# A pairwise bilinear tower: more units in the batch form, and one list of work for all engines

## The edit

- `BATCH_Q` has 12 pairs in place of 7: a chunk has 76 duos (38 quads) and 48 batch units.
- One list, `ORDER`, gives all engines their order. A transpose of one or two pairs, and that of the batch rows, is a unit in the ring `y_ps`; VectorE copies it out. Only the tower uses the bank that was `side_ps`, and its matmuls are placed one at a time between groups of units.
- The third bank of sums holds 6 quads only; the batch rows of four pairs and the dense inputs are added into it by `mix`, with a matmul by the identity.
- VectorE sums a part of the batch units by `tensor_reduce` (every fourth in the first chunk, every sixth later); ScalarE sums the others, a few columns at a time.
- `special` is filled by 4 DMAs on SyncE's queue in place of 4 copies on ScalarE.
- Rings: rows 3 to 4, products 6 to 4, batch products 3 to 4.

```diff
-ROW_RING = 3
+ROW_RING = 4
 XT_RING = 22
 Y_RING = 3
-PRODUCT_RING = 6
-BATCH_RING = 3
+PRODUCT_RING = 4
+BATCH_RING = 4
 Z_RING = 4
 SPECIALS = PAIRS // 4
-BATCH_Q = (4, 6, 8, 9, 10, 12, 13)
+BATCH_Q = tuple(range(KEPT, PAIRS))
+MIXED = 4
+SPECIAL_BEHIND = {5: 0, 8: 1, 12: 2}
+BURST = 4
+WAITS = 8
+GRAIN = 4
+FILL = 3
+LAYERS_FROM = 3
+SECOND = (0, 2)
+AHEAD = 6
+TURN_AT = {6: 0, 8: 2, 10: 4, 12: 7, 14: 10}
...
+def first_chunk():
+    steps, turned, done, quads, ahead, duos, batches = [], 0, 0, 0, 0, [], []
+    queue = list(DUO)
+    for q in range(PAIRS):
+        if turned <= q:
+            steps.append(("turn", 0, (q,)))
+            turned = q + 1
+        while queue and top_pair(queue[0]) <= q:
+            duos.append(queue.pop(0))
+        if q in BATCH_Q:
+            batches += [("batch", 0, q, t) for t in range(CHUNK_TILES[0])]
+        while duos or batches:
+            if q >= WAITS and q < PAIRS - 1 and len(duos) < BURST and len(batches) < BURST:
+                break
+            burst = min(len(duos), BURST - done % 2)
+            steps += [("duo", 0, a) for a in range(done, done + burst)]
+            done += burst
+            del duos[:burst]
+            if q + 1 >= WAITS and q < PAIRS - 1 and len(duos) < BURST and turned == q + 1:
+                steps.append(("turn", 0, (q + 1,)))
+                turned = q + 2
+            if q == PAIRS - 1 and len(duos) < 3 * BURST and ahead < AHEAD:
+                steps.append(("turn", 1, (ahead, ahead + 1)))
+                ahead += 2
+            steps += batches[:FILL]
+            del batches[:FILL]
+            for quad in range(quads, done // 2):
+                if quad == (Z_BANKS - 1) * Z_QUADS:
+                    steps.append(("mix", 0))
+                steps.append(("sum", 0, quad))
+            quads = done // 2
+    return steps
+def later_chunk(c, layers):
+    steps, turned, batches = [], set(range(AHEAD)), []
+    queue = list(BATCH_Q)
+    bursts, last = DUOS // BURST, c == CHUNKS - 1
+    ends = bursts - 2 if last else bursts
+    total = len(BATCH_Q) * CHUNK_TILES[c] + len(TURN_AT) + (1 if last else 1 + AHEAD // 2)
+    placed = 0
+    for b in range(bursts):
+        steps += [("duo", c, a) for a in range(b * BURST, b * BURST + BURST)]
+        fill = [("turn", c, (q, q + 1)) for q in TURN_AT if TURN_AT[q] == b]
+        turned.update(q for turn in fill for q in turn[2])
+        if b == 2:
+            fill.append(("turn_batch", c - 1))
+        if not last and b >= bursts - AHEAD // 2:
+            first = AHEAD - 2 * (bursts - b)
+            fill.append(("turn", c + 1, (first, first + 1)))
+        if last and b == bursts - 1:
+            fill.append(("turn_batch", c))
+        placed += len(fill)
+        while batches and placed < total * (b + 1) // ends:
+            fill.append(batches.pop(0))
             placed += 1
...
+        if b == LAYERS_FROM:
+            layers += [("layer", c - 1) + piece for piece in LAYERS]
+        steps += layers[:1]
+        del layers[:1]
+        steps += fill
+        while queue and queue[0] in turned:
+            q = queue.pop(0)
+            batches += [("batch", c, q, t) for t in range(CHUNK_TILES[c])]
+        if layers and (last or b % 5 in SECOND):
+            steps += layers[:1]
+            del layers[:1]
+        for quad in range(2 * b, 2 * b + 2):
+            if quad == (Z_BANKS - 1) * Z_QUADS:
+                steps.append(("mix", c))
+            steps.append(("sum", c, quad))
+    assert not batches
+    return steps
+def work_order():
+    order, layers = first_chunk(), []
+    for c in range(1, CHUNKS):
+        order += later_chunk(c, layers)
+    assert not layers
+    return order
+ORDER = work_order()
...
+DVE_SUMS = {unit for n, unit in enumerate(BATCH) if n % (6 if unit[1] else 4) == 1}
...
+                        pool.wait_ge(unit_done, UNIT_OF[BATCH[last_batch(c - 2, BATCH_Q)]] + 1)
+                    elif q >= KEPT + ROW_RING:
+                        pool.wait_ge(unit_ready, TURN_OF[c, q - ROW_RING] + 1)
+                    elif q >= KEPT and c:
+                        pool.wait_ge(unit_ready, TURN_OF[c - 1, q - ROW_RING + PAIRS - KEPT] + 1)
...
+            def place_dense(c):
+                for m in range(4):
+                    tiles, first = CHUNK_TILES[c], tile_of(c, 0)
+                    sp.dma_start(z_batch[:, 0:tiles, 0, 32 * m + 32 - 4:32 * m + 32],
+                                 dense[:, first:first + tiles, 4 * m:4 * m + 4]).then_inc(dense_landed, 16)
+            def place_special(c, u):
+                n = c * SPECIALS + u
+                if n:
+                    before = ("duo", (n - 1) // SPECIALS, DUO.index(("special", (n - 1) % SPECIALS, None)))
+                    sp.wait_ge(unit_done, UNIT_OF[before] + 1)
+                sp.wait_ge(unit_done, TURN_OF[c, 4 * u + 3] + 1)
+                low, high = slice(0, E), slice(E, P)
+                sp.dma_start(special[low, 1, 0:width(c)], x_of(c, 4 * u)[low, :]).then_inc(special_landed, 16)
+                sp.dma_start(special[high, 1, 0:width(c)], x_of(c, 4 * u + 1)[low, :]).then_inc(special_landed, 16)
+                sp.dma_start(special[high, 0, 0:width(c)], x_of(c, 4 * u + 2)[high, :]).then_inc(special_landed, 16)
+                sp.dma_start(special[low, 0, 0:width(c)], x_of(c, 4 * u + 3)[high, :]).then_inc(special_landed, 16)
...
+            def turn(y, c, pairs):
+                for n, q in enumerate(pairs):
+                    if q < KEPT:
+                        pe.wait_ge(kept_landed[q], landings(c))
+                    else:
+                        uses, own = (PAIRS - KEPT) // ROW_RING, (q - KEPT) // ROW_RING + 1
+                        before = uses * landings(c - 1) if c else 0
+                        pe.wait_ge(rows_landed[(q - KEPT) % ROW_RING], before + own * 2 * CHUNK_TILES[c] * 16)
+                    for t in range(CHUNK_TILES[c]):
+                        last = nc.tensor.transpose(y[:, n, t * P:(t + 1) * P],
+                                                   rows_of(c, q, t).rearrange("p h e -> p (h e)"), identity[:])
+                last.then_inc(unit_ready, 1)
+            def wait_for_batches(c, blocks):
+                upto = last_batch(c, blocks)
+                pe.wait_ge(batch_summed["scalar"], batches_summed("scalar", upto))
+                if batches_summed("vector", upto):
+                    pe.wait_ge(batch_summed["vector"], batches_summed("vector", upto))
+            def turn_batch(y, c):
+                wait_for_batches(c, BATCH_Q)
+                for t in range(CHUNK_TILES[c]):
+                    last = nc.tensor.transpose(y[:, 0, t * P:(t + 1) * P], z_batch[:, t, 1, :], identity[:])
+                last.then_inc(unit_ready, 1)
+            def mix(c):
                 pe.wait_ge(bank_kept, (c + 1) * Z_BANKS - 1)
...
+                wait_for_batches(c, BATCH_Q[:MIXED])
+                pe.wait_ge(dense_landed, (c + 1) * 4 * 16)
+                pe.wait_ge(z_cleared, 1)
+                for t in range(CHUNK_TILES[c]):
+                    last = nc.tensor.matmul(sum_ps[:, t * P:(t + 1) * P], z_batch[:, t, 0, :], identity[:],
+                                            start=(t == 0), stop=False)
+                last.then_inc(mixed, 1)
...
+            def layer(c, l, n, kb):
+                if kb == 0 and group(c, l, n):
+                    pe.wait_ge(layer_kept, group(c, l, n))
+                if l == 1:
+                    if n == 0 and kb == 0 and c == 0:
+                        pe.wait_ge(weights_landed, 5 * 16)
+                    if n == 0 and kb < Z_BANKS:
+                        pe.wait_ge(bank_kept, c * Z_BANKS + kb + 1)
+                    elif n == 0:
+                        pe.wait_ge(unit_done, UNIT_OF["turn_batch", c] + 1)
+                    last = nc.tensor.matmul(layer_ps[:, 0:width(c)], w1_sb[:, kb, n * P:n * P + P], z_of(c, kb),
+                                            start=(kb == 0), stop=(kb == 3))
+                elif l == 2:
+                    last = nc.tensor.matmul(layer_ps[:, 0:width(c)], w2_sb[:, kb, n * P:n * P + P], h1_sb[:, kb, 0:width(c)],
+                                            start=(kb == 0), stop=(kb == 3))
+                else:
+                    last = nc.tensor.matmul(layer_ps[out_row(c):out_row(c) + 32, 0:width(c)], w3_sb[:, kb, :], h2_sb[:, kb, 0:width(c)],
+                                            start=(kb == 0), stop=(kb == 1))
+                if kb == 3 or l == 3 and kb == 1:
+                    last.then_inc(layer_ready, 1)
...
+            def sum_pair(unit, column):
+                n = BATCH_OF[unit]
+                if column == 0:
+                    act.wait_ge(unit_done, UNIT_OF[unit] + 1)
+                    if unit[1] and unit[2:] == (BATCH_Q[0], 0):
+                        act.wait_ge(mixed, unit[1])
+                    if unit[1] and unit[2:] == (BATCH_Q[MIXED], 0):
```

(178 more changed lines are left out.)

362 lines of the change are left out of this document (126 added, 236 removed).

## What the kernel has to compute

```python
# B=2048 samples, F=32 fields, E=64, all float32
e = stack([tbl_f[ids[:, f]] for f in range(32)], axis=1)         # (2048, 32, 64), 512 row gathers of 128
row, col = triu_indices(32, k=1)                                 # 496 pairs of fields
z = einsum('bpe,fpe,bpf->bp', e[:, row], kernel, e[:, col])      # one 64x64 matrix a pair
h = concatenate([z, dense_ctx], axis=1)                          # 496 + 16 = 512
h = maximum(h @ W_top1 + b_top1, 0)                              # 512 -> 512
h = maximum(h @ W_top2 + b_top2, 0)                              # 512 -> 256
y = h @ W_top3                                                   # 256 -> 1
```

## The kernel as it stood

| what | value |
|---|---|
| median of 3 runs | 1187.01 us (1183.21 to 1187.1) |
| the profiled execution's own time, and its span | 1185.47 us, 1183.6 us |
| TensorE matmul busy | 859.7 us (73%) |
| VectorE busy | 576.3 us (49%) |
| ScalarE busy | 558.7 us (47%) |
| GpSimd busy | 485.1 us (41%) |
| granted TensorE clock, mean | 0.864 |
| chain that ended last: TensorE / another core or an unknown queue / issue | 57% / 21% / 10% |

### One profiled run, no edit

One profiled execution on the slowest core, in us unless ns is written; L12 is line 12 of the kernel. 1 busy time (PEld: TensorE's weight loads), 2 busy tenths in 40 slices (PEclk: granted clock), 3 DMA queues, 4 the chain that ended last, 5 costly groups with the idle time before them and its releaser, 6 DMA issues.

```text
span 1183.6 us, 13664 instructions
## 1 busy us (share of the span) xinstructions
PE 859.7 (73%) x4064; PEld 291.9 (25%) x4064; DVE 576.3 (49%) x499; ACT 558.7 (47%) x3757; POOL 485.1 (41%) x518
## 2 busy tenths in 40 slices
PE   0325868318888798904798888970588879898999
PEld 0102222102233233301233222320122323333333
DVE  0113556216764466603576445550367545567880
ACT  0014657306542575712573257660456236576851
POOL 7736652753125544273421536347322353522000
PEclk9757889758998899955999879995789989999999
DMA  9101100110001000010000001001000000100000
GB/s 351 37 13 21 25 19 10 24 21 11 9 9 19 19 16 18 11 26 14 16 9 8 18 14 22 16 14 27 14 10 10 14 20 13 20 10 10 1 2 0
DMA packets 21890, 27.82 MB, mean 24 GB/s; under 512 B 11060, under 2 KB 11316, under 8 KB 21688
## 3 DMA queue, kind: packets, MB, share of 16 engines
q0 software_dynamic: 16384, 16.81, 7.2%
q1 hardware_dynamic: 5432, 10.14, 2.4%
HBM read 26.91 MB, written 0.01 MB: 23 GB/s over the span
## 4 chain that ended last, share of the span: by engine, by line
PE 57%; another core or an unknown queue 21%; issue 10%; DVE 6%; ACT 5%; DVEq 0%; ACTq 0%
PE y_ps L395 23%; PE sum_ps L421 13%; PE y_ps L407 8%; DVE products L577 5%; PE side_ps L330 4%; ACT batch_products L529 3%; PE side_ps L311 3%; PE side_ps L337 2%; DVE batch_products L577 2%; PE y_ps L399 1%; PE y_ps L354 1%; PE y_ps L409 1%; PE y_ps L396 1%; ACT xt L454 1%
## 5 line engine op out<-in xcount | busy, mean ns | idle before, releaser
L577 DVE TENSOR_TENSOR products<-y_ps,xt 128x1024 f32<-128x1024 f32 x368 | 432.5, 1219 | 536.8 <-remote 243.5
L273 POOL DMA_INDIRECT rows<-tbl_dram,idx x384 | 363.2, 946 | 551.7 <-PE side_ps L311 430.4
L395 PE MATMUL y_ps<-xt,kernel_sb 64*128 64x512 f32 x736 | 394.4, 659 | 255.2 <-issue 119.3
L529 ACT ACTIVATE batch_products<-batch_products 128x64 f32<-128x64 f32 x1792 | 431.6, 247 | 225.8 <-DVE batch_products L577 173.0
L396 PE MATMUL y_ps<-xt,kernel_sb 64*128 64x512 f32 x736 | 394.7, 659 | 0.0
L529 ACT ACTIVATION_READ_ACCUMULATOR batch_products<-batch_products 128x1 f32 x1792 | 346.2, 193 | 43.8 <-issue 43.8
L395 PEld LDWEIGHTS y_ps<-xt,kernel_sb 64*128 64x128 f32 x736 | 129.9, 196 | 463.5 <-issue 255.5
L421 PE MATMUL sum_ps<-products,selector 128*32 128x512 f32 x1536 | 202.4, 634 | 14.9 <-DVE products L577 8.8
L577 DVE TENSOR_TENSOR batch_products<-y_ps,kept_rows 128x1024 f32<-128x1024 f32 x112 | 136.4, 1218 | 35.5 <-remote 23.5
L407 PE MATMUL y_ps<-kernel_sb,xt 64*128 64x512 f32 x224 | 132.2, 673 | 15.4 <-issue 10.3
L273 POOL DMA_INDIRECT kept_rows<-tbl_dram,idx x128 | 121.2, 947 | 40.3 <-issue 38.7
(11 more groups left out here) (45 smaller groups left out, 264.8 us busy)
## 6 DMA issues: line engine op xcount, KB each, us to landing
kernel_sb<-pair_kernel_dram SPq DMA_DIRECT2D x15, 512.0 KB, 4.9
rows<-tbl_dram,idx POOLq DMA_INDIRECT x384
kept_rows<-tbl_dram,idx POOLq DMA_INDIRECT x128
w_sb<-w_dram SPq DMA_DIRECT2D x1, 1024.0 KB
w_sb<-w_dram SPq DMA_DIRECT2D x1, 512.0 KB
kernel_sb<-pair_kernel_dram SPq DMA_DIRECT2D x1, 256.0 KB, 3.4
idx<-ids_dram SPq DMA_DIRECT2D x1, 192.0 KB
z_batch<-dense_dram SPq DMA_DIRECT2D x4, 32.0 KB
```

Source lines behind the costliest of these rows:

```text
L273: pool.indirect_dma_start(rows_of(c, q, t)[:, h, :], None, tables[j], bass.IndirectOffsetOnAxis(ap=idx[:, c, t, j:j + 1], axis=0)).then_in ...
L395: nc.tensor.matmul(y[:, 0, :], kernel_sb[low, d, :], x_of(c, q)[low, :], start=True, stop=True)
L529: last = nc.scalar.activation(product, product, ACT.Copy, accum_out=z_batch[:, t, column:column + 1])
L577: nc.vector.tensor_tensor(into, y[:], by, ALU.mult).then_inc(unit_multiplied, 1)
```

## Timing with the edit

The edit cost 9.5% of the run time.

The changed kernel takes 1300.1 us (median of 9 runs, 1291.51 to 1303.19), the kernel before 1186.18 us (10 runs, 1183.1 to 1188.6). The ratio is 1.0955, 95% interval 1.0931 to 1.098: it is slower by 9.6%, and 1300.1 us lies far above the predicted range.

What follows compares the result with a forecast made beforehand. It took TensorE to set the pace wherever its instructions arrive, the rest being mostly stalls beside gathers. Sum: 1187 - 33 (TensorE work) - 15 (transposes in the ring) + 10 (gathers) to 1149 us, range 1090 to 1205.

Steps and rivals of the forecast that it cites:

- the term for the gathers: GpSimd's gathers: longer opening run costs about 10 us, later runs of 16 and 48 maybe another 10; sum counted +10.
- over 100 us of standstills: Gather bursts in the kernel before: three, each stalling the engines about 35 us, cost over 100 us.
- The strongest way to slower: 48 gathers in a row lengthen three stalls by 15 to 20 us, runs of 16 stop TensorE: 1215 us; slower 0.22.
- The work that goes: TensorE: sums lose 42 us, units moved to batch form give 9 us back, so work falls by 33 us.
- this work lies on the path: TensorE: nearly all of the 33 us taken away is on the path outside the stalls.
- transposes in the ring give 10 to 20 us more: Transposes in the three-deep ring stop taking turns on one side bank: may give 10 to 20 us, 15 in the sum.
- ScalarE fits: ScalarE: 156 of 192 batches, 16 sums each at about 0.24 us, 600 us, copies lost; it has room.
- late delivery of instructions: All engines beside gathers: waits with no named cause, about 35 us a burst, read as instruction delivery held up.

## Afterwards

### Why the prediction was wrong

**The main cause.** The change made the kernel slower by 9.6% because it bunches the row gathers. Transposes by two pairs free two row slots at once, and with one more slot GpSimd issues 16 gathers in a row, and 32 or 48 where a group meets the next one or the kept rows; while a run of gathers lasts longer than about eight, all other engines nearly stop: 20 us deep in such runs of the changed kernel hold 4.16 and 6.36 us of matmuls (400 to 420 and 500 to 520 us). The same bunching put into the old kernel, with its order and sums kept, took 1295.84 us against 1172.92 us, a ratio of 1.1038. (It has five product slots in place of six; behind its last gather TensorE is busy 89.97 of 90 us, so the slots don't hold it up.) The changed kernel with some waits added on GpSimd that break up the longest runs took 1191.93 us against 1170.36 us, a ratio of 1.0168. So 92 of the 112 us lost go away with the bunching alone. Which part the pairs have in it and which the fourth row slot was not measured. The four kernels line up by the number of gathers that come behind the eighth of their run, of 336 issued after the first 300 us:

| kernel | gathers behind the eighth of a run | ratio to the kernel before |
|---|---|---|
| before | 104 | 1 |
| changed, gathers paced | 110 | 1.0168 |
| changed | 200 | 1.0955 |
| before, gathers in sixteens | 200 | 1.1038 |

The 90 gathers more between the second and third line cost 92 us, about 1 us each, and the 96 more between the first and last line 122 us, about 1.3 us each: close to the 1.25 us from one gather to the next. The count isn't all of it: with gathers as dear as in the kernel before, the paced kernel would take about 906.8 + 254.8 = 1161.6 us (the changed kernel with the gathers of the last three chunks left out, and what these cost the old one), and it took 1191.93.

**The step that failed: the term for the gathers.** The prediction gave 10 us for a longer opening run and another 10 us for runs of 16 and 48 in later chunks, and its sum counted only one of the two. With the gathers of the last three chunks left out, the old kernel took 915.53 us in place of 1170.36, and the changed one 906.82 us in place of an estimated 1282.1 (its ratio of 1.0955 carried to the chip of these runs); so those 384 gathers cost 254.8 us before, where the prediction had read over 100 us of standstills, and 375.3 us after: 120.5 us more in place of about 10. The strongest way to slower had the right mechanism, and a chance of 0.22 for its side, but 1215 us: it added 15 to 20 us for each of three runs of 48, and had no price of its own for a run of 16. Two runs of 48 came, and they weren't the worst of it; what is new are twelve runs of 16, where there were five. Windows of the kernel before, 60 us over a run of 40, 25 us from the first gather of two runs of 16, and 20 us with a run of eight (start and end, length, busy us of TensorE's matmuls and weight loads, VectorE, ScalarE and GpSimd with their instructions, clock, DMA share, GB/s):

```profile
500.00:560.00 60.00, 15.73 (x62) 4.72 (x56) 8.50 (x9) 9.60 (x70) 34.59 (x37) 0.57 0.10 20
358.23:383.23 25.00, 20.75 (x94) 7.45 (x92) 10.49 (x9) 3.56 (x6) 15.14 (x16) 0.86 0.12 23
387.80:412.80 25.00, 18.09 (x74) 6.24 (x68) 8.50 (x8) 14.71 (x83) 15.12 (x16) 0.80 0.11 22
560.00:580.00 20.00, 16.11 (x82) 5.62 (x80) 12.67 (x11) 12.50 (x97) 7.41 (x9) 0.91 0.08 15
```

The same of the changed kernel, over a run of 48 and two of its runs of 16:

```profile
480.00:540.00 60.00, 18.75 (x44) 4.50 (x44) 8.10 (x7) 7.54 (x36) 38.76 (x41) 0.57 0.12 23
436.69:461.69 25.00, 13.99 (x52) 4.04 (x52) 9.55 (x9) 9.29 (x68) 15.14 (x16) 0.77 0.11 21
921.21:946.21 25.00, 12.57 (x50) 3.50 (x48) 7.91 (x8) 8.34 (x63) 15.14 (x16) 0.71 0.19 43
```

The 25 us from the first gather of a run of 16 hold 12.57 to 19.29 us of matmuls in the changed kernel (mean of twelve 14.6), and 18.09 to 20.77 in the old one (mean of five 19.4). So the trace of the kernel before would have priced a run of 16 at about half of what it then cost; a trial with its gathers bunched would have told. Why its own five runs were cheaper was not tested; eight matmuls of the tower ran in each of them.

**The work that goes: right, and a little smaller.** 33 us less of TensorE work was forecast. Without the later gathers the matmuls were busy 773.9 us against 800.4: 26.5 us. The sums themselves fell by 41.1 us (202.4 to 161.3), against 42 counted.

**That this work lies on the path: right. That transposes in the ring give 10 to 20 us more: not seen.** Without the later gathers TensorE is busy 198.34 of 200 us between 300 and 500 us in the old kernel and 198.58 in the changed one: there work that goes shortens the kernel, and a better order can win nothing. But the changed kernel does 8.8, 7.5 and 3.6 us less of matmuls in the first three stretches of 100 us, about 20 us in all, so that only 8.7 us of the 26.5 are left at the end. Its opening run has 64 gathers in place of 56, about 10 us more, as forecast; where the rest of these 20 us comes from was not taken apart.

**ScalarE fits: right for its busy time, too simple for the rest.** It is busy 661.5 of 1297.3 us. But within runs of gathers one of its sums starts 2.8 us after the other in place of 0.24 us, and with 14 of 16 sums left out the changed kernel took 1233.44 us in a single run, 49 us under the estimate for the whole one. More sums on ScalarE cost time beside the gathers, some of it in the opening already; this may be what is left over the kernel before once the gathers are paced, but that remainder was not taken apart.

**What the clock adds.** The changed kernel's matmuls are busy 874.4 us at a mean clock of 0.813, and with paced gathers 829.5 us at 0.881, with the same 3776 matmuls. After a standstill the clock is at 0.50, the lower of its two levels, 1.2 GHz, and the first matmul of a unit takes 1.22 us where it takes 0.69 at full clock. So each run is paid for twice, in idle time and in slow matmuls behind it.

**What stays open** is why the gathers hold up the other engines. Reading it as late delivery of instructions, as the prediction did, fits: ScalarE's sums, which wait for nothing in the kernel, keep their length and lose time between them. No run shows it directly. The Trainium skill (Runtime: NRT & Kernel Launch, Instruction fetch mechanics) says that each engine's sequencer fetches its program by a DMA queue of its own in 16 KiB blocks, and that this is mostly hidden; of the two instruction queues in the trace of the changed kernel one moved 0.49 MB in 30 packets, about 16 KB each, which agrees, and the other 0.43 MB in 52, about 8 KB each, which doesn't. If the reading is right, the fetch isn't hidden beside gathers; but late blocks alone would not explain that ScalarE, deep in such a run, pauses about 1.2 us before almost every instruction.

### What to carry to other kernels

Before an order of work is changed, look at when it frees the buffers that gathers wait for: the number of gathers in a row is part of the design, and freeing two buffers at once doubled it here, from eight to 16. Price the gathers by the time of the kernel with most of them left out (255 of 1170 us here), not by GpSimd's or the DMA engines' busy time. Price longer runs by bunching the gathers of the old kernel (1295.84 against 1172.92 us here), not by the few long runs that its trace happens to hold: these would have given half. Where runs are long, a few waits on the gathering engine, set at points of the other engines' work, spread them without adding work to any other engine (92 us here).

### What the runs showed of the hardware that was not expected

- Gathers that use the DMA engines 0.13 to 0.14 of the time hold up engines that are at work on other data: 384 gathers of 128 rows of 256 bytes cost 254.8 us in the kernel before, 0.66 us each, and by estimate 0.98 us each in the changed one (375.3/384).
- The hold-up grows with the run: on ScalarE it sets in about 8 us after the first gather, grows over some 10 us more (pauses of 0.40, 0.92, 1.2 us), and is gone soon after the run (in the kernel before, the last gather of a run of 40 starts at 543.42 us, and VectorE works again from 547.48 us). A run of eight isn't free: 20 us with one held 16.11 us of matmuls, where windows without gathers hold up to 20.00. GpSimd itself keeps its 1.25 us from gather to gather all along.
- It strikes TensorE, VectorE and ScalarE (27.64 us of standing on TensorE and 29.07 us on VectorE in one run of 48, both put down to nothing in the kernel). The Trainium skill (SBUF — State Buffer, Who interferes with whom) says that DMA never contends with a compute engine and that only VectorE and GpSimd share a port pair; a lock on that pair would not explain TensorE and ScalarE, so what is shared here would be something else, which these runs don't name.
